# VectorE weights and adds the gathered samples in pieces of 512 columns

## What was changed

The weighting of a tile, one multiplication of 1536 or 2048 columns, becomes three or four of 512; the sum, one addition of 1024 columns of result, becomes two of 512. Both are now generators, and between two pieces, and after the last, the slot takes one step of every side chain. The chains called `late` join ahead of the weighting instead of behind it. The waits count pieces (`g_weighted`) as they counted tiles. `fill` and `drain` are as they were.

```diff
808.60 2.28 DVE L1098 TENSOR_TENSOR G<-G,w 128x2048 f32<-128x2048 f32 x1
808.74 2.95 POOL L423 DMA_INDIRECT G<-in_fm_rows,idx  x1 [0.31 <-issue]
...
811.88 1.22 DVE L1110 TENSOR_TENSOR g<-G 128x1024 f32<-128x1024 f32 x1
...
814.23 0.95 POOL L423 DMA_INDIRECT G<-in_fm_rows,idx  x1 [0.30 <-issue] -59,6 +59,8 808.60 2.28 DVE L1098 TENSOR_TENSOR G<-G,w 128x2048 f32<-128x2048 f32 x1
808.74 2.95 POOL L423 DMA_INDIRECT G<-in_fm_rows,idx  x1 [0.31 <-issue]
...
811.88 1.22 DVE L1110 TENSOR_TENSOR g<-G 128x1024 f32<-128x1024 f32 x1
...
814.23 0.95 POOL L423 DMA_INDIRECT G<-in_fm_rows,idx  x1 [0.30 <-issue]
 
 SCALED = [2, 2, 2, 0, 0, 0, 2, 2]
 TURN_FIRST = (5, 6)
+PIECE = 2
+PIECES = [(POINTS - k) // PIECE for k in SCALED]
 GATHER = 16 * POINTS
 
 
808.60 2.28 DVE L1098 TENSOR_TENSOR G<-G,w 128x2048 f32<-128x2048 f32 x1
808.74 2.95 POOL L423 DMA_INDIRECT G<-in_fm_rows,idx  x1 [0.31 <-issue]
...
811.88 1.22 DVE L1110 TENSOR_TENSOR g<-G 128x1024 f32<-128x1024 f32 x1
...
814.23 0.95 POOL L423 DMA_INDIRECT G<-in_fm_rows,idx  x1 [0.30 <-issue] -1093,21 +1095,28 808.60 2.28 DVE L1098 TENSOR_TENSOR G<-G,w 128x2048 f32<-128x2048 f32 x1
808.74 2.95 POOL L423 DMA_INDIRECT G<-in_fm_rows,idx  x1 [0.31 <-issue]
...
811.88 1.22 DVE L1110 TENSOR_TENSOR g<-G 128x1024 f32<-128x1024 f32 x1
...
814.23 0.95 POOL L423 DMA_INDIRECT G<-in_fm_rows,idx  x1 [0.30 <-issue]
             def weight_samples(n, b, par, t):
                 dve.wait_ge(gather_in[t], GATHER * (b + 1))
                 dve.wait_ge(offset_step, (b + 1) * OFFSET_STEPS)
-                at = 4 * SCALED[t]
-                view = G[:, t, :].rearrange("p (k c) -> p k c", c=CH)[:, at:, :]
-                V.tensor_tensor(view, view, w4[par][:, t, at:].unsqueeze(2).to_broadcast([P, 4 * POINTS - at, CH]),
-                                ALU.mult).then_inc(g_weighted, 1)
+                for k in range(SCALED[t], POINTS, PIECE):
+                    view = G[:, t, k * 4 * CH:(k + PIECE) * 4 * CH].rearrange("p (k c) -> p k c", c=CH)
+                    V.tensor_tensor(view, view, w4[par][:, t, 4 * k:4 * (k + PIECE)].unsqueeze(2).to_broadcast([P, 4 * PIECE, CH]),
+                                    ALU.mult).then_inc(g_weighted, 1)
+                    yield
 
             def sum_samples(n, b, t):
 
-                dve.wait_ge(g_weighted, n + 1)
+                dve.wait_ge(g_weighted, b * sum(PIECES) + sum(PIECES[:t + 1]))
                 if SCALED[t]:
 
                     dve.wait_ge(g_scaled, b * sum(k > 0 for k in SCALED) + sum(k > 0 for k in SCALED[:t + 1]))
                 if due(2 * (n - 1)):
                     dve.wait_ge(t_full, 2 * (n - 1))
                 view = G[:, t, :].rearrange("p (k x c) -> p k x c", x=2, c=2 * CH)
-                V.tensor_tensor(g2[t % 2][:], view[:, :, 0, :], view[:, :, 1, :], ALU.add).then_inc(g_summed, 1)
+                for h in range(2):
+                    ks = slice(h * POINTS // 2, (h + 1) * POINTS // 2)
+                    op = V.tensor_tensor(g2[t % 2][:, ks], view[:, ks, 0, :], view[:, ks, 1, :], ALU.add)
+                    if h == 0:
+                        yield
+                op.then_inc(g_summed, 1)
+                yield
 
             def scores_of(n, b, par, t):
                 dve.wait_ge(kv_full, 2 * n + 2)
808.60 2.28 DVE L1098 TENSOR_TENSOR G<-G,w 128x2048 f32<-128x2048 f32 x1
808.74 2.95 POOL L423 DMA_INDIRECT G<-in_fm_rows,idx  x1 [0.31 <-issue]
...
811.88 1.22 DVE L1110 TENSOR_TENSOR g<-G 128x1024 f32<-128x1024 f32 x1
...
814.23 0.95 POOL L423 DMA_INDIRECT G<-in_fm_rows,idx  x1 [0.30 <-issue] -1396,10 +1405,10 808.60 2.28 DVE L1098 TENSOR_TENSOR G<-G,w 128x2048 f32<-128x2048 f32 x1
808.74 2.95 POOL L423 DMA_INDIRECT G<-in_fm_rows,idx  x1 [0.31 <-issue]
...
811.88 1.22 DVE L1110 TENSOR_TENSOR g<-G 128x1024 f32<-128x1024 f32 x1
...
814.23 0.95 POOL L423 DMA_INDIRECT G<-in_fm_rows,idx  x1 [0.30 <-issue]
                 drain([offset_norm(0, 0)])
                 drain([offset_gelu(0)])
                 drain([positions(0, 0)])
-                weight_samples(0, 0, 0, 0)
-                sum_samples(0, 0, 0)
-                weight_samples(1, 0, 0, 1)
-                sum_samples(1, 0, 1)
+                drain([weight_samples(0, 0, 0, 0)])
+                drain([sum_samples(0, 0, 0)])
+                drain([weight_samples(1, 0, 0, 1)])
+                drain([sum_samples(1, 0, 1)])
                 dve.wait_ge(consts_in, 16 * len(CONSTS))
 
             def body(b, par, nxt):
808.60 2.28 DVE L1098 TENSOR_TENSOR G<-G,w 128x2048 f32<-128x2048 f32 x1
808.74 2.95 POOL L423 DMA_INDIRECT G<-in_fm_rows,idx  x1 [0.31 <-issue]
...
811.88 1.22 DVE L1110 TENSOR_TENSOR g<-G 128x1024 f32<-128x1024 f32 x1
...
814.23 0.95 POOL L423 DMA_INDIRECT G<-in_fm_rows,idx  x1 [0.30 <-issue] -1415,19 +1424,21 808.60 2.28 DVE L1098 TENSOR_TENSOR G<-G,w 128x2048 f32<-128x2048 f32 x1
808.74 2.95 POOL L423 DMA_INDIRECT G<-in_fm_rows,idx  x1 [0.31 <-issue]
...
811.88 1.22 DVE L1110 TENSOR_TENSOR g<-G 128x1024 f32<-128x1024 f32 x1
...
814.23 0.95 POOL L423 DMA_INDIRECT G<-in_fm_rows,idx  x1 [0.30 <-issue]
                     chains = chains + mid
                     fill(chains, 2)
                     scores_shift(n)
+                    chains = chains + late
                     if t < TILES - 2:
-                        weight_samples(n + 2, b, par, t + 2)
+                        for _ in weight_samples(n + 2, b, par, t + 2):
+                            fill(chains)
                     elif nxt:
-                        weight_samples(n + 2, b + 1, 1 - par, t + 2 - TILES)
-                    chains = chains + late
-                    fill(chains, 1)
+                        for _ in weight_samples(n + 2, b + 1, 1 - par, t + 2 - TILES):
+                            fill(chains)
                     attend(n)
                     chains = chains + last
                     if t < TILES - 2:
-                        sum_samples(n + 2, b, t + 2)
+                        for _ in sum_samples(n + 2, b, t + 2):
+                            fill(chains)
                     elif nxt:
-                        sum_samples(n + 2, b + 1, t + 2 - TILES)
-                    fill(chains)
+                        for _ in sum_samples(n + 2, b + 1, t + 2 - TILES):
+                            fill(chains)
                     attend_sum(n)
                     fill(chains)
                     attend_recip(n)
```

## The program it belongs to

```python
ref = reference_points(B, H, W)                        # 1024 queries per image
q_feat = bilinear_sample(feature_map, ref[:, :, None, :])[:, :, 0]
queries = q_feat @ W_q.T
h = gelu(layer_norm(q_feat @ W_o1 + b_o1, ln_g, ln_b))
off = (h @ W_o2 + b_o2).reshape(B, Nq, NHEAD, 2) * OFFSET_SCALE
sampling_points = ref[:, :, None, :] + off * scale     # 8 points per query
sampled = bilinear_sample(feature_map, sampling_points)
#   v00*(1-wx)*(1-wy) + v01*wx*(1-wy) + v10*(1-wx)*wy + v11*wx*wy
keys, values = einsum(sampled, W_k), einsum(sampled, W_v)
attn = softmax(einsum('bnhd,bnphd->bnhp', q, k) / sqrt(dh))
out = einsum('bnhp,bnphd->bnhd', attn, v)
...
h = h + _L0_attn_ref(_layernorm(h))                    # recurrence and ten taps
h = h + _L0_ffn_ref(_layernorm(h))                     # router, top 2 of 6 experts
```

## Where the time went without the edit

| | |
|---|---|
| median of 3 runs | 1777.77 us (1772.26 to 1782.32) |
| span of the profiled execution | 1778.6 us |
| GpSimd (POOL) busy | 1274.9 us, 72% |
| GpSimd waits for the indices, whole span | 21.5 us, 6 times |
| VectorE (DVE) busy | 1389.3 us, 78%, 3746 instructions |
| VectorE busy between 500 and 700 us | 173.99 us |
| VectorE waits for gathers, whole span | 84.7 us, 45 times |
| TensorE (PE) busy | 1399.7 us, 79% |
| ScalarE (ACT) busy | 715.5 us, 40% |
| mean granted TensorE clock | 0.927 |

### Its profile

The page is one execution under the profiler, slowest core; times in us unless marked ns, Lnnn a source line. Parts: engine busy times, 40 slices in busy tenths (PEclk is TensorE's granted clock), DMA queues, the critical chain, the costliest instruction groups (busy, mean ns, idle before and its releaser), DMA issues.

```text
span 1778.6 us, 28736 instructions
## 1 busy us (share of the span) xinstructions
PE 1399.7 (79%) x8672; PEld 1116.0 (63%) x8672; DVE 1389.3 (78%) x3746; ACT 715.5 (40%) x1937; POOL 1274.9 (72%) x1052
## 2 busy tenths in 40 slices
PE   1343676888888888888887888887878888889897
PEld 1343565766767676766766676665757676767574
DVE  4376878879798888979798888979698898987422
ACT  0212224353453525353453535353353535353532
POOL 4788887877787788877777788877777787874000
PEclk9966778999999999999899999999899999999999
DMA  3332323233333423233332423333332323231000
GB/s 113 106 105 80 113 81 114 82 96 103 97 106 91 122 81 112 84 98 101 100 100 86 123 79 100 96 100 100 99 107 81 120 81 102 84 100 52 5 5 9
DMA packets 75336, 160.71 MB, mean 90 GB/s; under 512 B 38688, under 2 KB 40224, under 8 KB 72992
## 3 DMA queue, kind: packets, MB, share of 16 engines
q0 software_dynamic: 49152, 134.28, 25.6%
q1 hardware_dynamic: 26016, 24.39, 4.5%
HBM read 154.09 MB, written 4.51 MB: 89 GB/s over the span
## 4 chain that ended last, share of the span: by engine, by line
POOL 53%; issue 20%; PE 14%; DVE 9%; ACT 2%; DMA 1%; DVEq 0%; POOLq 0%; SPq 0%; ACTq 0%
POOL G L423 52%; DVE g L1110 2%; PE pA L449 2%; PE ring L606 2%; PE ring L585 2%; PE ring L581 2%; PE ring L594 2%; POOL qc L406 2%; PE kv L481 1%; DMA G<-in_fm_rows,idx 1%; PE pA L536 1%; DVE av L1140 1%; DVE states L1211 1%; ACT G L775 1%; PE ring L608 1%
## 5 line engine op out<-in xcount | busy, mean ns | idle before, releaser
L423 POOL DMA_INDIRECT G<-in_fm_rows,idx x1024 | 1195.2, 1167 | 330.3 <-issue 308.5
L481 PE MATMUL kv<-wkv,sT 128*128 128x128 f32 x2048 | 295.4, 304 | 174.2 <-DVE prodv L1133 166.0
L481 PEld LDWEIGHTS kv<-wkv,sT 128*128 128x128 f32 x2048 | 272.9, 214 | 211.2 <-DVE prodv L1133 123.8
L1098 DVE TENSOR_TENSOR G<-G,w 128x1536 f32<-128x1536 f32 (+1 forms) x128 | 250.2, 1955 | 84.9 <-DMA G<-in_fm_rows,idx 84.7
L775 ACT ACTIVATE G<-G,w 128x64 f32<-128x64 f32 x640 | 161.5, 335 | 348.4 <-DMA G<-in_fm_rows,idx 343.9
L829 ACT ACTIVATE a<-ring,b 128x384 f32<-128x384 f32 x288 | 163.9, 579 | 155.8 <-PE ring L585 100.3
L581 PE MATMUL ring<-X,w 128*128 128x384 f32 x288 | 132.8, 562 | 76.0 <-ACT a L829 43.2
L1110 DVE TENSOR_TENSOR g<-G 128x1024 f32<-128x1024 f32 x128 | 172.6, 1348 | 0.7 <-ACT G L775 0.7
L766 ACT ACTIVATE sT<-tbank 128x512 f32<-128x512 f32 x256 | 136.7, 584 | 62.5 <-PE tbank L470 62.4
L470 PE MATMUL tbank<-ident,g 128*128 128x128 f32 x1024 | 139.0, 281 | 21.0 <-DVE g L1110 21.0
L470 PEld LDWEIGHTS tbank<-ident,g 128*128 128x128 f32 x1024 | 123.3, 148 | 35.2 <-DVE g L1110 21.9
(11 more groups left out here) (134 smaller groups left out, 2210.3 us busy)
## 6 DMA issues: line engine op xcount, KB each, us to landing
qc<-in_qcorn SPq DMA_DIRECT2D x16, 1024.0 KB, 5.0
G<-in_fm_rows,idx POOLq DMA_INDIRECT x1024
out<-fin SPq DMA_DIRECT2D x32, 96.0 KB, 2.2
corner_w<-in_wtab SPq DMA_DIRECT2D x1, 1024.0 KB, 6.9
out<-fin SPq DMA_DIRECT2D x16, 64.0 KB
w<-in_w_in SPq DMA_DIRECT2D x2, 192.0 KB, 2.5
H<-in_txt SPq DMA_DIRECT2D x16, 19.2 KB
out<-fin SPq DMA_DIRECT2D x16, 19.2 KB
```

The lines of the kernel that those rows point to most:

```text
L423: nc.gpsimd.indirect_dma_start(out=G[:, t, k * 4 * CH:(k + 1) * 4 * CH], out_offset=None, in_=fm_rows, in_offset=bass.IndirectOffsetOnAxis ...
L481: mm = nc.tensor.matmul(kv[:, k, :], sT[t % 2][:, k, :], wkv[:], start=True, stop=True)
L1098: V.tensor_tensor(view, view, w4[par][:, t, at:].unsqueeze(2).to_broadcast([P, 4 * POINTS - at, CH]), ALU.mult).then_inc(g_weighted, 1)
```

## Expected

GpSimd's gathers and VectorE were taken to share the limit. A net 1.5 us in each of 12 later batches, 18 us, plus 17 us early, made 35 us less: 1743 us, range 1708 to 1792.

## On the chip

Faster: a run takes 4.7% less time than it did.

The changed kernel takes 1693.34 us (median of 4 runs, 1689.02 to 1695.42) against 1776.68 us for the kernel before in the same comparison: the ratio is 0.9529, with a 95% interval of 0.9505 to 0.9553. That is 83 us less; 35 us less was forecast.

What follows compares the result with a forecast made beforehand.

Steps and rivals of the forecast that it cites:

- The stalls: GpSimd's gathers: long VectorE operations slow them, costing 222 us, 14 us per batch; one beside a 2.28 us weighting took 2.95 us.
- The first batches: Early batches, limited by gathers: forecast to win 15 to 20 us, entered in the sum as 17 us.
- the cap on the later batches: Each of 12 later batches: at most 2.3 us of VectorE's gather wait plus part of 4 us exponential waits; 1.5 us net.
- what a late gather costs: VectorE's gather waits, 25.5 us between 300 and 1430 us, 2.3 us per later batch; exponential waits counted apart, for side steps.
- the price of the added instructions: VectorE: 27 more instructions per batch at 0.16 us each cost 4.3 us, most hidden by overlap and side steps.
- The way to a slower kernel: Side steps delay the value product; keys wait 0.3 us more on 128 tiles, instructions unhidden: 1851 us, half 1806; slower 0.19.

Runs made afterwards that it cites:

- run 137: Not a label: 137 counts held gathers in the run with pieces but no side steps between them, against the kernel before; 1710.68 us.

## Looking back

### Why the gain came out more than twice as large as predicted

**Main cause.** The kernel is 83 us faster (1776.68 to 1693.34 us) because VectorE's long weightings and sums no longer hold up the indirect gathers that GpSimd issues. The stalls of the 1024 gathers fell from 226.5 to 94.2 us. In the trace of before, the gathers that a weighting overlaps just after their start make up 142 us of these stalls and those that a sum overlaps 82 us, so nearly all. With the pieces alone, no side steps between them, the kernel took 1710.68 against 1779.13 us, 68 us less; with the side steps alone, the operations left whole, it took 1782.11 us, no gain. With one more fill of about 1 us on GpSimd behind the gathers of each tile, and the instructions of VectorE as in the changed kernel, it took 1818.48 us, so GpSimd's time reaches the end. The side steps (one instruction of every side chain of VectorE, taken between the pieces) add their 17 us only where the pieces have made GpSimd faster: with pieces alone GpSimd waits 125.6 us for indices, as VectorE is now the later of the two, and with the steps 62.9 us. With them VectorE's wait for the exponentials goes from 38.9 to 15.4 us and its busy time from 1421.1 to 1393.3 us.

**The stalls: the cause was right.** The prediction named VectorE's long operations, from one gather of 2.95 us beside a weighting of 2.28 us, which ended 0.8 us after it. The rest of the trace of before agrees: 229 gathers that began under a weighting or a sum were over 30 ns longer than the median, and all of them ended 0.81 to 0.91 us after the end of that operation, though they began anywhere from 0.08 to 1.26 us after its start. In the mean a weighting of 2048 columns cost 1.53 us of stall, one of 1536 columns 0.86 us and a sum of 1024 columns 0.64 us; in the changed kernel a piece of 512 columns cost 0.14 us (94.2 us over 688 pieces). That took 8.3 us of stall off each batch (14.2 to 5.9). With four pieces back to back for 2.52 us the gather among them took 1.03 us, and in that run 137 of 148 held gathers ended some 0.82 us after the first piece that they met, though another followed directly; only 11, all at the sum, were held through two. So the hold almost always ended with the instruction. Why a VectorE operation holds a gather no run here shows.

**The first batches: right in kind, a little small.** They were forecast to win 15 to 20 us, as gathers limit them; the first three won 22 us, which is what GpSimd was busy less in them (242.8 to 220.8 us). The prediction gives no source for the 17 us that stand for them in its sum, and no run shows that term; the 22 us are what the traces show in its place.

**The step that failed: the cap on the later batches.** The prediction took GpSimd and VectorE to share the limit. It capped each later batch at VectorE's 2.3 us of gather wait plus part of 4 us of waits for the exponentials, charged the added instructions against it and kept 1.5 us. Measured were 4.7 us per batch over eleven batches. What VectorE waits is not the cap, as GpSimd alone filled the period of a batch (99.3 of 100.5 us). Between the fourth and the fifteenth writing of the indices, first of the kernel before, then of the changed one, busy time (PE, its weight loads, DVE, ACT, POOL, then clock and DMA) and waits of GpSimd:

```profile
325.47:1430.93 1105.46, 935.99 (x5980) 745.19 (x5980) 945.92 (x2576) 489.09 (x1331) 878.61 (x718) 0.95 0.33 99
```

```profile
POOL G L423 <- issue: 213.3, 703, 0.3
POOL G L423 <- DVE idx L1078: 14.0, 5, 5.3
```

```profile
303.38:1357.59 1054.21, 915.28 (x5969) 737.01 (x5967) 950.58 (x2873) 490.51 (x1331) 789.00 (x719) 0.96 0.36 104
```

```profile
POOL G L425 <- issue: 212.2, 697, 0.3
POOL G L425 <- DVE idx L1080: 48.1, 10, 7.5
POOL qc L408 <- DMA qc<-in_qcorn: 4.2, 3, 2.2
```

Before, GpSimd's work and the gaps between gathers were 99.3 us of a period of 100.5 us; it waited 1.3 us. After, they are 91.0 us of 95.8 us, and it waits 4.8 us. So 8.2 us came off GpSimd's round, 3.5 us of them went into new waits, mostly for indices, and 4.7 us reached the end. On VectorE's side two terms of the forecast sum were mis-sized.

The first is what a late gather costs. VectorE waits for a gather directly at its weighting, and again behind ScalarE. In this kernel's program ScalarE has the scaling of a later tile first, then the moves of its turned samples, and only then the exponential of the next tile, and the trace shows it take them in that order. A piece of ScalarE's timeline in the kernel before, start us, length us:

```profile
857.09 2.02 ACT L775 ACTIVATE G<-G,w 128x64 f32<-128x64 f32 x8 [7.18 <-DMA G<-in_fm_rows,idx]
859.02 1.05 ACT L766 ACTIVATE sT<-tbank 128x512 f32<-128x512 f32 x2
859.98 0.24 ACT L781 ACTIVATE probs<-shifted 128x64 f32<-128x64 f32 x1
```

VectorE had the shifted scores ready at 856.27 us:

```profile
856.04 0.23 DVE L1128 TENSOR_TENSOR shifted<-scores,smax 128x64 f32<-128x64 f32 x1
```

ScalarE waited 7.18 us for a gather, scaled, moved, and came to the exponential at 859.98 us, 3.7 us after its input. The trace books the wait of VectorE that follows on the exponential, not on the gather. It was no single case: of VectorE's 55 waits for the exponentials (64.6 us) 36, with 53.0 us, came after a wait of ScalarE for a gather that ended only when the shifted scores were ready; with the pieces alone 16 such waits with 17.9 us are left. So most of the exponentials' waits were gather waits under another name, and the prediction counted all of them as something that only side steps could fill. ScalarE's own wait for gathers, in total, times, longest, before and after the change:

```profile
ACT G L775 <- DMA G<-in_fm_rows,idx: 343.9, 63, 15.4
```

```profile
ACT G L777 <- DMA G<-in_fm_rows,idx: 179.0, 32, 15.4
```

The waits of VectorE over the whole span show both paths, first of the kernel before, then of the changed one:

```profile
DVE G L1098 <- DMA G<-in_fm_rows,idx: 84.7, 45, 11.8
DVE prodv L1133 <- ACT probs L781: 64.6, 55, 2.1
DVE fin L1326 <- PE ring L608: 57.7, 27, 3.1
DVE a L1316 <- PE ring L594: 54.7, 38, 9.2
DVE prodk L1115 <- PE kv L481: 25.3, 24, 3.1
```

```profile
DVE fin L1335 <- PE ring L610: 65.7, 34, 3.1
DVE a L1325 <- PE ring L596: 65.5, 41, 7.8
DVE G L1100 <- DMA G<-in_fm_rows,idx: 37.4, 16, 11.8
DVE prodk L1124 <- PE kv L483: 15.7, 21, 3.0
DVE prodv L1142 <- ACT probs L783: 15.4, 17, 1.9
```

Gather waits fell by 47.3 us and exponential waits by 49.2 us; the waits for the experts' matmuls (`fin` and `a`) rose from 112.4 to 131.2 us together and took 18.8 us of that back. The waits for the exponentials fell from 64.6 to 38.9 us with the pieces alone, to 45.3 us with the side steps alone, and to 15.4 us with both: 25.7 us, 19.3 us and 49.2 us, so the two roughly add up.

The second is the price of the added instructions. The prediction put it at 4.3 us per batch and let "most" of it be hidden; that is 69 us in all. With the pieces alone VectorE was busy for 1421.1 us, 31.8 us more than before; with the steps between them for 1393.3 us, only 4.0 us more, 0.25 us per batch, although 432 instructions were added. A piece lasted 680 ns, but the operation behind it started about 0.08 us before it ended, in both runs with pieces and in the kernel before (the prediction took 0.1 us). The 27.8 us less of busy time are the other thing that the side steps bring: 15.5 us of them are more overlap between neighbouring operations (286.9 against 271.4 us), the other 12.3 us shorter operations, 8 us of these beside GpSimd's query multiplications. That the overlap comes from steps of one chain, each of which needs the one before, being spread between pieces is likely but was not shown.

**The way to a slower kernel did not open.** It was that side steps put off the value product of VectorE, on which TensorE's projection waits, so that keys come later. TensorE's wait for the product did rise, from 166.0 to 180.8 us, but VectorE's wait for the keys fell from 25.3 to 15.7 us: TensorE had room.

**What stays open.** How the 17 us of the side steps divide between the waits for the exponentials, the busy time and the earlier indices was not tried, nor was any piece smaller than 512 columns. TensorE's mean granted clock rose from 0.927 to 0.942 and its busy time fell from 1399.7 to 1365.2 us. What that added was not separated; in the kernel before only 14% of the chain that ended last lay with TensorE, and in the later batches the clock was 0.95 and 0.96.

### What to carry to other kernels

First add up, over a steady batch, the busy time and the issue gaps of each engine: the one that fills the period (here GpSimd, 99.3 of 100.5 us) sets the pace, and the waits of another are no cap on what it can win (4.7 us per batch here, where 1.5 us were forecast from VectorE's waits). When GpSimd issues indirect gathers without a pause, look in the timeline for gathers that are longer than the median and for the VectorE operation that ends just before each does: the excess of the mean over the median, times the count, is what shorter operations can take off GpSimd's time at most (221 ns times 1024, 226 us, here, of which 132 us came off). Issuing a long multiplication or addition in pieces can pay even without work between them, as it did here (68 us), where the engine that was held up was the one that set the pace. And follow a wait through the work that stands ahead on the engine waited for before using it as a cap: an exponential that came late was, in this kernel, often a gather that came late (36 of 55 waits).

### What the runs showed of the hardware

The hold mostly lasted one instruction: GpSimd got in between two multiplications that followed each other without idle time (1.03 us for the gather among four of them; 137 of 148 held gathers ended about 0.82 us after the first of two such pieces, 11 only after the second).

VectorE was held too: in the kernel before, a sum of 1024 columns, 1.2 us otherwise, that met GpSimd's query multiplication of 4.5 us took 5.4 us, four times (the first at 426 us). What holds it no run here shows.

The fills of the slower GpSimd show no hold: of the 128 fills of 1024 columns 31 overlapped a weighting or a sum of VectorE, and all 128 took 965 to 980 ns.

```profile
L434 POOL MEMSET spare<- x128: 965/970/980, 51.6 to 1662.4; 128x1024 f32 x128
```
